# Gated experts: the sums over slots with tokens on the rows, and rows repeated by DMA

## The chip, the cores and the metric

One core of a Trainium2 chip runs the whole kernel. The metric is the device time of one execution in microseconds, the median of several. The core has five engines with a queue each: TensorE (PE in the profile; its weight loads are PEld), VectorE (DVE), ScalarE (ACT), GpSimd (POOL) and SyncE (SP), which issues the DMAs. Engines wait for each other by semaphores only, and each works through its queue in order.

## The reference, cut to what matters

The kernel is a decoder block of three stages, each with a residual and a layer norm. The change is in the second one:

```python
h = jax.nn.relu(jnp.einsum('edi,bsi->bsed', proj_in, x))        # 8 experts, D = 256, I = 128
o = jnp.einsum('eid,bsed->bsei', proj_out, h)
onehot = jax.nn.one_hot(ensembles, E, dtype=x.dtype)
gate = jnp.einsum('bks,bkse->bse', weights, onehot)             # sum over K = 64 slots
return jnp.einsum('bsei,bse->bsi', o, gate)
```

There are 128 sequences of 64 tokens. Every token has, for each of 64 slots, a weight and the number of one of eight experts; its gate for an expert is the sum of the weights of the slots that name that expert. The gate multiplies the expert's output, or, as here, its hidden layer. The logits of the third stage's router are made at the end of this stage.

## The kernel before

The gated stage (`gated_experts`) works on 16 chunks (NCH) of 512 tokens (CW), after some 20 us in which weights are loaded and split. A chunk is 16 units (U1): two halves of 128 hidden columns for each of eight experts. Float precision is kept by splitting operands into a high and a low part, so that each product is three matmuls. One unit goes through the engines so:

- `project` on TensorE (L881 to L883): three matmuls into one bank of `psH`.
- `gate` on VectorE (L1010), the gating instruction: relu of the bank times the gate row of the expert, `hg`.
- `high` on ScalarE (L935): the high part `hh`. Then the low part `hl = hg - hh`, on GpSimd (L820) for the units in `POOL1`, on VectorE (L1017) for the others, one unit after its gating instruction.
- `add` on TensorE (L899 to L901), three units later (`LAG1`): three matmuls that sum into `psOut`.

`hg`, `hh` and `hl` are rings of four units, and `psH` has two banks, so `project(u)` waits for the gating instruction of unit u - 2.

The gates come with the slots on the partitions. Per expert VectorE makes one mask of 512 columns (`mask`, L1029: weight where the number equals the expert); the 64 slots stand twice on the 128 partitions, with the weights' low part on one half and their high part on the other, made by two GpSimd instructions a chunk (L812, L814). A matmul with ones (L892) sums over the slots and gives the sum to all 128 partitions at once; ScalarE copies it to `gs` (L941). This runs two units ahead of the gating, in the same queues.

While a chunk runs, the chunk before is finished: its sum is copied (`oT`), transposed at unit 3 (`F oT`, L859), added to the residual at unit 4 (L1040, L1046 on VectorE), normalized (GpSimd L824 and L826 at unit 5, ScalarE L953 at units 7 and 8), transposed again at unit 9 (`F xT`), copied by ScalarE (`x2T`, `XTh`), split on GpSimd (L830), and used for the router's logits at unit 11 (`F rt`, L867). At units 12 to 14 VectorE makes the router's softmax and the two largest (L1058 to L1091). All of this is written out by hand: `step(u, place)` puts VectorE's small pieces between the gating instructions, and `GATED`, a `Plan`, says after which unit TensorE does a transpose and which of two spare banks it fills.

Of the kernel before, what the change touches and what calls it, by code (L numbers as in the profile page):

```python
# [15 lines left out]
P = 128  # L16
B = 128
L = 64
# [61 lines left out]
class Plan:  # L80
# [3 lines left out]
    def __init__(self, slots):  # L84
        self.slots = slots
        every = [n for s in slots for n in s]
        self.items = {"A": [n for n in every if n[0] == "A"], "F": [n for n in every if n[0] == "F"], "AF": every}
        assert len(every) % 2 == 0

    def at(self, c, name):  # L90

        a, f, af = (self.items[i] for i in ("A", "F", "AF"))
        if isinstance(c, int) and c <= 0:
            n = (c + 1) * len(a) + a.index(name)
            return n % 2, n // 2 + 1
        if isinstance(c, int) and c >= NCH - 1:
            n = 2 * len(a) + len(af) * (NCH - 2) + (c - NCH + 1) * len(f) + f.index(name)
            return n % 2, n // 2 + 1
        n = af.index(name)
        return n % 2, (c - 1) * (len(af) // 2) + len(a) + n // 2 + 1  # L100
# [9 lines left out]
def loads_of(c, par):  # L110

    return 16 * c + 32 - 16 * par
# [571 lines left out]
POOL1 = (1, 2, 4, 5, 7, 8, 11, 12, 13, 14, 15)  # L684
GATED = Plan([[], [], [], ["F oT"], [], [], [], [], [], ["F xT"], [], ["F rt"], [], [], [], ["F cT"]])
MASKS = 4
# [3 lines left out]
def gated_experts(nc, k, ctx_w, itok, w_in, w_out, wr):  # L690

    with ExitStack() as ctx:
        def sb(name, shape, dt=F32):
            return ctx.enter_context(nc.sbuf_tensor(name, shape, dt))
# [13 lines left out]
        ones = sb("ones", [P, P], F32R)  # L708
        wts, ids = sb("wts", [P, 2, CW]), sb("ids", [P, 2, CW], I32)
        whl = sb("whl", [P, 2, CW], F32R)  # L710
        wm = sb("wm", [P, MASKS, CW], F32R)
        lower = sb("lower", [P, 1])
        freeing = sb("freeing2", [1, 1])
        gs = sb("gs", [P, 2, CW])
# [16 lines left out]
        psH = [ps(f"psH{i}", [P, 512]) for i in range(2)]  # L731
        psG = [ps(f"psG{i}", [P, 512]) for i in range(2)]
# [11 lines left out]
        split = sem("gate_weights_split")  # L744
# [3 lines left out]
        spread = sem("gate_spread")  # L748
        gs_kept = sem("gate_in_sbuf")
# [22 lines left out]
        @block.sync  # L772
        def _(sp):
            def load(c, par):
                for src, dst in ((ctx_w, wts), (itok, ids)):
                    for half in range(2):
                        rows = dst[L * half:L * half + L, par].rearrange("k (b s) -> k b s", b=BC)
                        sp.dma_start(rows, src[bass.ds(BC * c, BC)].rearrange("b k s -> k b s")
                                     ).then_inc(gates_loaded[par], 16)
# [10 lines left out]
            for pair in range((NCH - 2) // 2):  # L790
                sp.wait_ge(masked, E1 * (2 * pair + 1))
                load(2 * pair + 2, 0)
                sp.wait_ge(masked, E1 * (2 * pair + 2))
                load(2 * pair + 3, 1)

        @block.gpsimd
        def _(pool):
            pool.memset(ones[:].bitcast(F32), 1.0).then_inc(consts, 1)
            pool.memset(pr0[:], BIG).then_inc(consts, 1)
            pool.memset(lower[:], 0.0).then_inc(consts, 1)  # L800
            pool.wait_ge(consts, 3)
            pool.memset(lower[L:2 * L], 1.0).then_inc(consts, 1)
            pool.wait_ge(consts, 4)
            own = Own(pool, own_p)

            def body(c, par, scores, prepare, finish):
                n = 1 - par
                if prepare:

                    pool.wait_ge(gates_loaded[n], 2 * loads_of(c + 1, n))  # L810
                    wait(pool, masked, E1 * c)
                    own.add(pool.tensor_scalar(whl[:, n], wts[:, n], lower[:, 0:1], None, ALU.mult))  # L812
                    own.settle()
                    pool.tensor_tensor(whl[:, n], wts[:, n], whl[:, n].bitcast(F32), ALU.subtract  # L814
                                       ).then_inc(split, 1)
                for u in range(U1):
                    if scores and u in POOL1:
                        wait(pool, added, U1 * c + u - 3)
                        pool.wait_ge(hi_made, U1 * c + u + 1)
                        pool.tensor_tensor(hl[:, u % 4], hg[:, u % 4], hh[:, u % 4].bitcast(F32), ALU.subtract  # L820
                                           ).then_inc(lo_made["gpsimd"], 1)
# [10 lines left out]
                if own.n:  # L832
                    own.restart()

            run_bodies(pool, body)
            pool.wait_ge(xl_kept, NCH)

        @block.tensor
        def _(pe):
            pe.wait_ge(consts, 2)  # L840
# [4 lines left out]
            def body(c, par, scores, prepare, finish):  # L845
# [6 lines left out]
                def item(name):  # L852
# [3 lines left out]
                    if name == "F oT":  # L856
                        pe.wait_ge(oT_kept, c)
                        for t in range(TC):
                            last = pe.transpose(bank[:, P * t:P * t + P], oT[:, P * t:P * t + P], ident[:])  # L859
                    elif name == "F xT":  # L860
# [16 lines left out]
                def project(u):  # L877
                    wait(pe, gated, U1 * c + u - 1)
                    chunk = bass.ds(c * CW, CW)
                    bank = psH[u % 2]  # L880
# [22 lines left out]
                for u in range(U1):  # L903
                    if scores:
                        project(u)
                    if u % 2 == 1 and (scores if u < U1 - 1 else prepare):
                        spread_gate(u)
# [8 lines left out]
        def _(act):  # L916
# [5 lines left out]
            def body(c, par, scores, prepare, finish):  # L922
# [14 lines left out]
                def keep_gate(u):  # L937
                    g = U1 // 2 * c + (u + 1) // 2
                    act.wait_ge(spread, g + 1)
                    wait(act, gated, 2 * g - 2)  # L940
                    act.copy(gs[:, (u + 1) // 2 % 2], psG[(u + 1) // 2 % 2][:]).then_inc(gs_kept, 1)  # L941

                for u in range(U1):
# [3 lines left out]
                    if u % 2 == 1 and (scores if u < U1 - 1 else prepare):  # L947
                        keep_gate(u)
                    if u in (7, 8) and finish:
# [5 lines left out]
                        last.then_inc(x2_made, 1)  # L955
                    if u == 10 and finish:
# [22 lines left out]
        def _(dve):  # L979
# [4 lines left out]
            dve.wait_ge(consts, 2)  # L984
# [8 lines left out]
            def body(c, par, scores, prepare, finish):  # L993
# [7 lines left out]
                def gate(u):  # L1001
                    g = U1 * c + u
                    if u % 2 == 0:
                        dve.wait_ge(gs_kept, U1 // 2 * c + u // 2 + 1)
# [5 lines left out]
                    stt(hg[:, u % 4], psH[u % 2][:], 0.0, gs[:, u // 2 % 2], ALU.max, ALU.mult).then_inc(gated, 1)  # L1010
# [11 lines left out]
                def mask(e):  # L1022

                    g, own_par = E1 * c + e, par if e < E1 else nxt
                    e %= E1
                    if e == 0:
                        dve.wait_ge(split, c + 2)
                    wait(dve, spread, g - MASKS + 1)
                    stt(wm[:, e % MASKS], ids[:, own_par], float(e), whl[:, own_par].bitcast(F32),  # L1029
                        ALU.is_equal, ALU.mult).then_inc(masked, 1)  # L1030

                def step(u, place):
                    at = (u, place)
                    if place == 2 and u % 2 == 1 and (scores if u < U1 - 4 else prepare):
                        mask((u + 3) // 2)
# [366 lines left out]
def setup(nc, ctx):  # L1402
    k = Kept()
    k.X = ctx.enter_context(nc.sbuf_tensor("X", [P, NCH * TC, D], F32))
    k.XTh = ctx.enter_context(nc.sbuf_tensor("XTh", [P, NCH * CW], F32R))
# [51 lines left out]
```

## Time and profile before

| | |
|---|---|
| median of 3 runs | 1464.19 us (1455.93 to 1466.03) |
| profiled execution | 1465.24 us, span 1463.4 us |
| busy share of the span | PE 86%, DVE 76%, ACT 58%, POOL 35% |
| mean granted TensorE clock | 0.934 |
| gated stage | from about 540 us to about 1,100 us |

The span is the time from the first to the last instruction. The busy shares are means over three stages with different limits, so they say little on the gated stage; the views below are taken from that stage. A granted clock of 1.00 is 2.4 GHz, 0.50 is 1.2 GHz, and a number between them is the mean over a stretch.

### The profile page before, as it was taken

The page shows a single profiled execution, that of the slowest core. Times are in us where ns is not written, and L with a number is a line of the kernel's source. Part 1 is how long each engine was busy: PE and PEld are TensorE (multiplying, and loading weights), DVE is VectorE, ACT ScalarE, POOL GpSimd, SP SyncE. Part 2 cuts the span into 40 slices and gives each one's busy share as a digit, 9 for nine tenths or more (in the row PEclk, how much of TensorE's full clock was granted, in tenths as well). Part 3 has the DMA queues.
Part 4 walks back from the last instruction along what each step waited for, and adds up shares of the span by engine and source line. Part 5 has one row for each costly group of instructions (what it writes and reads, how often), then busy time and mean ns, then how long its engine had stood idle before and what let it go on. Part 6 is the DMA issues. An engine that isn't in the chain of part 4 may idle for free. (4 is left out here: it accounts for less than half of the span.)

```text
span 1463.4 us, 27314 instructions
## 1 busy us (share of the span) xinstructions
PE 1255.9 (86%) x9815; PEld 911.6 (62%) x9842; DVE 1118.1 (76%) x2739; ACT 842.4 (58%) x1619; POOL 509.0 (35%) x458
## 2 busy tenths in 40 slices
PE   5888888888888837888898888888866999999996
PEld 2555666666666625666666666666644777777774
DVE  1688777877778737887888888888856888878885
ACT  3677777767777425545555545555544555555554
POOL 3011111111111124766667666567542222222222
PEclk9999999999999657999999999999987999999998
DMA  1000000000000011000000000000001000000001
GB/s 31 10 9 9 9 17 9 9 9 9 16 10 2 2 41 60 15 15 15 15 15 15 19 21 20 15 15 15 1 0 49 8 15 15 8 15 15 15 8 22
DMA packets 55222, 22.75 MB, mean 16 GB/s; under 512 B 35888, under 2 KB 54064, under 8 KB 55088
## 3 DMA queue, kind: packets, MB, share of 16 engines
q1 hardware_dynamic: 55088, 21.01, 5.9%
q8 instruction: 79, 1.29, 0.4%
q14 instruction: 55, 0.45, 0.1%
HBM read 16.80 MB, written 4.19 MB: 14 GB/s over the span
## 5 line engine op out<-in xcount | busy, mean ns | idle before, releaser
L820 POOL TENSOR_TENSOR hl<-hg,hh 128x512 fp32r<-128x512 f32 x176 | 248.0, 1416 | 188.3 <-ACT hh L935 151.0
L935 ACT CAST hh<-hg 128x512 fp32r<-128x512 f32 x256 | 158.6, 620 | 221.4 <-DVE hg L1010 221.3
L1010 DVE SCALAR_TENSOR_TENSOR hg<-psH,gs 128x512 f32<-128x512 f32 x256 | 171.0, 684 | 58.9 <-PE psH L883 56.5
L1302 ACT ACTIVATE sg<-psgate 128x512 f32<-128x512 f32 x144 | 85.8, 596 | 146.1 <-PE psup L1252 146.1
L1353 DVE TENSOR_TENSOR tu<-sg,psup 128x512 f32<-128x512 f32 x128 | 87.9, 686 | 63.7 <-ACT sg L1302 63.7
L1029 DVE SCALAR_TENSOR_TENSOR wm<-ids,whl 128x512 fp32r<-128x512 int32 x128 | 136.4, 1067 | 0.0
L1228 POOL TENSOR_TENSOR hl<-hg,hh 128x512 fp32r<-128x512 f32 x48 | 62.0, 1293 | 202.7 <-ACT hh L1309 202.7
L272 POOL TENSOR_TENSOR rstd<-vare,minus_half 128x4 f32<-128x4 f32 x16 | 16.3, 1018 | 334.2 <-DVE vare L645 334.2
L881 PE MATMUL psH<-XTh,Wih 128*128 128x512 f32 x256 | 114.4, 447 | 20.1 <-DVE hg L1010 19.3
L406 PE MATMUL psP<-ident,PR 128*128 128x128 f32 x512 | 93.1, 310 | 42.6 <-ACT PR L504 42.6
L420 PEld LDWEIGHTS psO<-VB,PT 128*64 128x64 f32 x2048 | 77.3, 142 | 58.7 <-ACT PT L498 30.1
L498 ACT COPY PT<-psP 128x512 f32<-128x512 f32 x128 | 74.7, 584 | 64.2 <-PE psP L406 64.2
L899 PE MATMUL psOut<-hh,Woh 128*128 128x512 f32 x256 | 104.5, 408 | 8.1 <-POOL hl L820 8.1
L882 PE MATMUL psH<-XTl,Wih 128*128 128x512 f32 x256 | 105.2, 411 | 0.0
L883 PE MATMUL psH<-XTh,Wil 128*128 128x512 f32 x256 | 104.1, 407 | 0.0
L901 PE MATMUL psOut<-hl,Woh 128*128 128x512 f32 x256 | 103.8, 406 | 0.0
L558 DVE TENSOR_REDUCE nmax<-psS 128x8 f32<-128x512 f32 x128 | 87.3, 682 | 21.3 <-PE psS L395 21.2
L900 PE MATMUL psOut<-hh,Wol 128*128 128x512 f32 x256 | 103.6, 405 | 0.0
L420 PE MATMUL psO<-VB,PT 128*64 128x18 f32 x2048 | 89.5, 217 | 10.9 <-DVE O L571 10.9
L504 ACT ACTIVATE PR<-PR 128x512 f32<-128x512 f32 x128 | 80.8, 631 | 30.2 <-DVE PR L563 30.2
L892 PE MATMUL psG<-wm,ones 128*128 128x512 f32 x128 | 55.3, 432 | 49.1 <-DVE wm L1029 48.8
L406 PEld LDWEIGHTS psP<-ident,PR 128*128 128x128 f32 x512 | 59.5, 152 | 56.3 <-ACT PR L504 51.8
(215 smaller groups left out, 3250.4 us busy)
## 6 DMA issues: line engine op xcount, KB each, us to landing
xin<-in_x SPq DMA_DIRECT2D x32, 128.0 KB, 2.8
wts<-in_ctx SPq DMA_DIRECT2D x32, 128.0 KB, 3.0
ids<-in_itok_BxS2xS SPq DMA_DIRECT2D x32, 128.0 KB, 3.1
out<-x3s SPq DMA_DIRECT2D x32, 128.0 KB, 2.4
hg<-in_w_in SPq DMA_DIRECT2D x4, 256.0 KB, 4.2
hg<-in_w_out SPq DMA_DIRECT2D x4, 256.0 KB, 4.2
hg<-in_w_up SPq DMA_DIRECT2D x2, 192.0 KB, 3.0
hg<-in_w_down SPq DMA_DIRECT2D x2, 192.0 KB, 3.3
```

The lines of the kernel that those rows point to most:

```text
L406: last = pe.transpose(psP[:, q], PR[:, (u - 1) % 2, 2 * q:2 * q + 2, :].rearrange("p a l -> p (a l)"), ident[:])
L420: last = pe.matmul(psO[L * b2:L * b2 + L, 18 * (4 * jp + q):18 * (4 * jp + q + 1)], PT[:, v % 2, q, L * b2:L * b2 + L], VB[:, vp, 2 * t + ...
L820: pool.tensor_tensor(hl[:, u % 4], hg[:, u % 4], hh[:, u % 4].bitcast(F32), ALU.subtract).then_inc(lo_made["gpsimd"], 1)
L881: pe.matmul(bank[:], Wih[:, u], XTh[:, chunk], start=True, stop=False)
L882: pe.matmul(bank[:], Wih[:, u], XTl[:, chunk], start=False, stop=False)
L883: pe.matmul(bank[:], Wil[:, u], XTh[:, chunk], start=False, stop=True).then_inc(hidden, 1)
L899: pe.matmul(o[:], Woh[:, v], hh[:, n], start=(v == 0), stop=False)
L900: pe.matmul(o[:], Wol[:, v], hh[:, n], start=False, stop=False)
L901: pe.matmul(o[:], Woh[:, v], hl[:, n], start=False, stop=(v == U1 - 1)).then_inc(added, 1)
L935: act.copy(hh[:, u % 4], hg[:, u % 4]).then_inc(hi_made, 1)
L1010: stt(hg[:, u % 4], psH[u % 2][:], 0.0, gs[:, u // 2 % 2], ALU.max, ALU.mult).then_inc(gated, 1)
L1029: stt(wm[:, e % MASKS], ids[:, own_par], float(e), whl[:, own_par].bitcast(F32), ALU.is_equal, ALU.mult).then_inc(masked, 1)
```

## The change

Weights and expert numbers now lie with the tokens on the partitions and the 64 slots along the row (they come transposed from the host). ScalarE makes the expert numbers of the next chunk floats. VectorE makes eight masks of 256 columns (four tiles of 64 slots) and two sums over the slots, each over four masks, for the next chunk: masks at units 0 to 7, sums at units 4 and 8. TensorE transposes the sums at unit 10 (`A gT`), ScalarE copies the eight rows, and SyncE stores them to memory and loads each row back to all 128 partitions. The matmuls with ones, ScalarE's copies of the gates and GpSimd's two preparations go. The banks that they used go to `psH`, which now has four. GpSimd has the low parts of units 0 to 8, 11 and 14, VectorE those of 9, 10, 12, 13 and 15 (before: 0, 3, 6, 9, 10).

```diff
-POOL1 = (1, 2, 4, 5, 7, 8, 11, 12, 13, 14, 15)
-GATED = Plan([[], [], [], ["F oT"], [], [], [], [], [], ["F xT"], [], ["F rt"], [], [], [], ["F cT"]])
-MASKS = 4
+GATED = Plan([[], [], [], ["F oT"], [], [], [], [], [], ["F xT"], ["A gT"], ["F rt"], [], [], [], ["F cT"]])
+POOL1 = (0, 1, 2, 3, 4, 5, 6, 7, 8, 11, 14)
+HELD = 4
+HALF = E1 // 2
+PICKS = E1 + 2
...
-        psH = [ps(f"psH{i}", [P, 512]) for i in range(2)]
-        psG = [ps(f"psG{i}", [P, 512]) for i in range(2)]
+        psH = [ps(f"psH{i}", [P, 512]) for i in range(HELD)]
...
+            def spread_gates(c):
+
+                m = c + 1
+                b, n = GATED.at(c, "A gT")
+                sp.wait_ge(emptied[b], n)
+                if m >= 1:
+                    for e in range(E1):
+                        sp.wait_ge(spread[e], 16 * m)
+                sp.dma_start(k.gate_rows[:], GT[:]).then_inc(GT_stored, 16)
+                sp.wait_ge(GT_stored, 16 * m + 16)
+                for e in range(E1):
+                    wait(sp, gated, U1 * c + 2 * e + 2)
+                    sp.dma_start(gs[:, e], k.gate_rows[e].partition_broadcast(P)).then_inc(spread[e], 16)
...
-                    pool.wait_ge(gates_loaded[n], 2 * loads_of(c + 1, n))
-                    wait(pool, masked, E1 * c)
-                    own.add(pool.tensor_scalar(whl[:, n], wts[:, n], lower[:, 0:1], None, ALU.mult))
-                    own.settle()
-                    pool.tensor_tensor(whl[:, n], wts[:, n], whl[:, n].bitcast(F32), ALU.subtract
-                                       ).then_inc(split, 1)
...
-                    wait(pe, gated, U1 * c + u - 1)
+                    wait(pe, gated, U1 * c + u - HELD + 1)
...
-                def spread_gate(u):
-
-                    e = (u + 1) // 2
-                    g = E1 * c + e
-                    e %= E1
-                    pe.wait_ge(masked, g + 1)
-                    wait(pe, gs_kept, g - 1)
-                    pe.matmul(psG[e % 2][:], ones[:], wm[:, e % MASKS], start=True, stop=True).then_inc(spread, 1)
...
+                    if u == 0 and prepare:
+                        act.wait_ge(gates_loaded[nxt], 2 * loads_of(c + 1, nxt))
+                        wait(act, masked, PICKS * (c + 1))
+                        act.copy(idsf[:], ids[:, nxt]).then_inc(ids_made, 1)
+                    if u == 10 and prepare:
+                        wait(act, GT_stored, 16 * (c + 1))
+                        bank, done = copied("A gT")
+                        act.copy(GT[:], bank[0:E1]).then_inc(done, 1)
...
                 def mask(e):
 
-                    g, own_par = E1 * c + e, par if e < E1 else nxt
-                    e %= E1
-                    if e == 0:
-                        dve.wait_ge(split, c + 2)
-                    wait(dve, spread, g - MASKS + 1)
-                    stt(wm[:, e % MASKS], ids[:, own_par], float(e), whl[:, own_par].bitcast(F32),
-                        ALU.is_equal, ALU.mult).then_inc(masked, 1)
+                    dve.wait_ge(ids_made, c + 2)
+                    done = PICKS * (c + 1)
+                    wait(dve, masked, done if e < HALF else done + HALF + 1)
+                    stt(wm[:, :, e % HALF], idsf[:], float(e), wts[:, nxt], ALU.is_equal, ALU.mult
+                        ).then_inc(masked, 1)
+
+                def total(half):
+
+                    dve.wait_ge(masked, PICKS * (c + 1) + (HALF + 1) * half + HALF)
+                    if half == 0 and c >= 0:
+                        b, n = GATED.at(c - 1, "A gT")
+                        dve.wait_ge(emptied[b], n)
+                    dve.reduce_sum(G[:, :, HALF * half:HALF * half + HALF], wm[:], axis=X_AXIS).then_inc(masked, 1)
 
                 def step(u, place):
                     at = (u, place)
-                    if place == 2 and u % 2 == 1 and (scores if u < U1 - 4 else prepare):
-                        mask((u + 3) // 2)
+                    if place == 2 and prepare and u in (HALF, E1):
+                        total(u // HALF - 1)
+                    if place == 2 and prepare and u < E1:
+                        mask(u)
```

VectorE's queue around units 4 and 5 (`hg` is a gating instruction, `y` the residual, `wm` a mask, `stats` and `mv` the norm's statistics, `G` a sum over slots), before:

```order
L1010 SCALAR_TENSOR_TENSOR hg<-psH,gs 128x512
L1040 TENSOR_TENSOR y<-aux,X 128x512
L1017 TENSOR_TENSOR hl<-hg,hh 128x512
L1046 BN_STATS stats<-y 128x6 x4
L1010 SCALAR_TENSOR_TENSOR hg<-psH,gs 128x512
L1050 BN_AGGR mv<-stats 128x2 x4
L1029 SCALAR_TENSOR_TENSOR wm<-ids,whl 128x512
```

and after:

```order
L997 SCALAR_TENSOR_TENSOR hg<-psH,gs 128x512
L1035 TENSOR_TENSOR y<-aux,X 128x512
L1023 TENSOR_REDUCE G<-wm 128x4x4
L1014 SCALAR_TENSOR_TENSOR wm<-idsf,wts 128x4x64
L1041 BN_STATS stats<-y 128x6 x4
L997 SCALAR_TENSOR_TENSOR hg<-psH,gs 128x512
L1045 BN_AGGR mv<-stats 128x2 x4
L1014 SCALAR_TENSOR_TENSOR wm<-idsf,wts 128x4x64
```

The low part of unit 3 has left VectorE, and a sum and a mask stand between the residual and its statistics.

VectorE's queue at unit 13, inside the router (`mx8b` and `pr` are its maxima and probabilities), before:

```order
L1077 MAX mx8b<-pr 128x8 x4
L1080 MATCH_REPLACE pr<-mx8b,pr 128x22 x4
L1029 SCALAR_TENSOR_TENSOR wm<-ids,whl 128x512
L1083 SCALAR_TENSOR_TENSOR cw<-pr 128x64
L1085 CAST cw<-cw 128x4x16
```

and after:

```order
L1072 MAX mx8b<-pr 128x8 x4
L1075 MATCH_REPLACE pr<-mx8b,pr 128x22 x4
L1004 TENSOR_TENSOR hl<-hg,hh 128x512
L1078 SCALAR_TENSOR_TENSOR cw<-pr 128x64
L1080 CAST cw<-cw 128x4x16
```

A mask has gone from there and the low part of unit 12 has come.

ScalarE's queue from unit 8 to unit 10 (`x2s` is the normalized tile, `x2T` its transpose, `hh` a high part), before:

```order
L953 ACTIVATE x2s<-y,shift,rstd 128x128 x2
L935 CAST hh<-hg 128x512
L941 COPY gs<-psG 128x512
L935 CAST hh<-hg 128x512
L959 COPY x2T<-aux 128x512
L962 CAST XTh<-x2T 128x512
```

and after:

```order
L932 ACTIVATE x2s<-y,shift,rstd 128x128 x2
L922 CAST hh<-hg 128x512 x2
L942 COPY GT<-aux 8x512
L946 COPY x2T<-aux 128x512
L949 CAST XTh<-x2T 128x512
```

The copy of the transposed sums now stands ahead of that of the normalized tile.

## Rows read from the trace of the kernel before

**Rows 1.** Busy us (and instructions) by engine in three stretches; clock, DMA share, GB/s last:

```profile
540.00:560.00 20.00, 0.31 (x1) 0.34 (x2) 10.66 (x12) 4.94 (x8) 5.73 (x5) 0.50 0.59 158
880.00:920.00 40.00, 35.69 (x141) 26.54 (x142) 31.80 (x73) 20.41 (x39) 25.75 (x20) 0.87 0.06 14
960.00:1000.00 40.00, 34.93 (x154) 25.82 (x154) 34.85 (x80) 20.40 (x40) 26.52 (x21) 1.00 0.06 14
```

**Rows 2.** TensorE in time, in the same round:

```profile
963.18 0.40 PE L882 MATMUL psH<-XTl,Wih 128*128 128x512 f32 x1
963.41 0.40 PE L883 MATMUL psH<-XTh,Wil 128*128 128x512 f32 x1
...
982.61 0.50 PE L892 MATMUL psG<-wm,ones 128*128 128x512 f32 x1 [1.64 <-DVE wm L1029]
```

**Rows 3.** TensorE in time: start us, us, engine, line; transposes of the finished sum:

```profile
590.44 0.66 PE L859 MATMUL aux<-ident,oT 128*128 128x128 f32 x4
...
692.97 0.63 PE L859 MATMUL aux<-ident,oT 128*128 128x128 f32 x4 [0.64 <-ACT oT L946]
...
724.33 0.63 PE L859 MATMUL aux<-ident,oT 128*128 128x128 f32 x4 [0.27 <-ACT oT L946]
...
1056.66 0.63 PE L859 MATMUL aux<-ident,oT 128*128 128x128 f32 x4 [0.62 <-ACT oT L946]
```

**Rows 4.** VectorE in time, one round: start us, us, what ended idle time:

```profile
963.52 0.68 DVE L1010 SCALAR_TENSOR_TENSOR hg<-psH,gs 128x512 f32<-128x512 f32 x1
...
967.68 0.69 DVE L1017 TENSOR_TENSOR hl<-hg,hh 128x512 fp32r<-128x512 f32 x1 [0.16 <-ACT hh L935]
968.29 0.68 DVE L1029 SCALAR_TENSOR_TENSOR wm<-ids,whl 128x512 fp32r<-128x512 int32 x1
...
974.67 1.78 DVE L1029 SCALAR_TENSOR_TENSOR wm<-ids,whl 128x512 fp32r<-128x512 int32 x1
...
976.50 0.67 DVE L1010 SCALAR_TENSOR_TENSOR hg<-psH,gs 128x512 f32<-128x512 f32 x1
...
980.94 1.62 DVE L1029 SCALAR_TENSOR_TENSOR wm<-ids,whl 128x512 fp32r<-128x512 int32 x1
...
985.35 0.69 DVE L1010 SCALAR_TENSOR_TENSOR hg<-psH,gs 128x512 f32<-128x512 f32 x1
...
995.13 0.86 DVE L1046 BATCH_NORM_STATS2 stats<-y 128x6 f32<-128x128 f32 x4
995.92 0.67 DVE L1010 SCALAR_TENSOR_TENSOR hg<-psH,gs 128x512 f32<-128x512 f32 x1
```

**Rows 5.** GpSimd in time, in the same round:

```profile
974.60 1.30 POOL L820 TENSOR_TENSOR hl<-hg,hh 128x512 fp32r<-128x512 f32 x1 [0.40 <-ACT hh L935]
```

**Rows 6.** Groups in 559:1081: busy us, mean ns | idle before, who ended it:

```profile
L820 POOL TENSOR_TENSOR hl<-hg,hh 128x512 fp32r<-128x512 f32 x174 | 245.5, 1417 | 185.9 <-ACT hh L935 148.7 <-PE psOut L901 37.1
...
L1010 DVE SCALAR_TENSOR_TENSOR hg<-psH,gs 128x512 f32<-128x512 f32 x256 | 171.0, 684 | 58.9 <-PE psH L883 56.5 <-POOL hl L820 1.2
...
L1029 DVE SCALAR_TENSOR_TENSOR wm<-ids,whl 128x512 fp32r<-128x512 int32 x128 | 136.4, 1067 | 0.0
...
L941 ACT COPY gs<-psG 128x512 f32<-128x512 f32 x128 | 74.5, 582 | 22.5 <-PE psG L892 22.3
```

**Rows 7.** Groups of VectorE's reductions in the first stage: busy us, mean ns | idle:

```profile
L558 DVE TENSOR_REDUCE nmax<-psS 128x8 f32<-128x512 f32 x128 | 87.3, 682 | 21.3 <-PE psS L395 21.2
...
L559 DVE TENSOR_REDUCE smax<-psS 128x8 f32<-128x280 f32 x128 | 56.1, 438 | 0.0
```

**Rows 8.** VectorE in time, at the start of the gated stage:

```profile
558.86 1.29 DVE L1029 SCALAR_TENSOR_TENSOR wm<-ids,whl 128x512 fp32r<-128x512 int32 x2
561.84 0.69 DVE L1010 SCALAR_TENSOR_TENSOR hg<-psH,gs 128x512 f32<-128x512 f32 x1 [1.69 <-PE psH L883]
```

**Rows 9.** DMA issues by target: count, KB each, median us to landing:

```profile
hg<-in_w_in SPq DMA_DIRECT2D x4, 256.0 KB, 4.2
...
Wq<-in_L_attn_Wq SPq DMA_DIRECT2D x1, 64.0 KB, 1.9
```

More of the change, by code:

```diff
@@ L87, in __init__ @@
         self.items = {"A": [n for n in every if n[0] == "A"], "F": [n for n in every if n[0] == "F"], "AF": every}
-        assert len(every) % 2 == 0
     def at(self, c, name):
         a, f, af = (self.items[i] for i in ("A", "F", "AF"))
-        if isinstance(c, int) and c <= 0:
+        if c <= 0:
             n = (c + 1) * len(a) + a.index(name)
-            return n % 2, n // 2 + 1
-        if isinstance(c, int) and c >= NCH - 1:
+        elif c >= NCH - 1:
             n = 2 * len(a) + len(af) * (NCH - 2) + (c - NCH + 1) * len(f) + f.index(name)
-            return n % 2, n // 2 + 1
-        n = af.index(name)
-        return n % 2, (c - 1) * (len(af) // 2) + len(a) + n // 2 + 1
+        else:
+            n = 2 * len(a) + len(af) * (c - 1) + af.index(name)
+        return n % 2, n // 2 + 1
     def now(self, u, prepare, finish):
@@ L706, in gated_experts @@
         identb = sb("identb", [P, P], BF16)
[L708 to L712, printed above, removed]
+        wts, ids = sb("wts", [P, 2, TC, L]), sb("ids", [P, 2, TC, L], I32)
+        idsf = sb("idsf", [P, TC, L])
+        wm = sb("wm", [P, TC, HALF, L])
+        G = sb("G", [P, TC, E1])
+        GT = sb("GT", [E1, CW])
         freeing = sb("freeing2", [1, 1])
-        gs = sb("gs", [P, 2, CW])
+        gs = sb("gs", [P, E1, CW])
         hg = sb("hg", [P, 4, CW])
@@ L743, in gated_experts @@
         masked = sem("gates_masked")
-        split = sem("gate_weights_split")
+        GT_stored = sem("gates_stored")
+        ids_made = sem("expert_numbers_as_float")
+        spread = [sem(f"gate{e}_spread") for e in range(E1)]
         filled = [sem(f"aux{i}_filled") for i in range(2)]
@@ L747, in gated_experts @@
         hidden = sem("hidden_filled")
-        spread = sem("gate_spread")
-        gs_kept = sem("gate_in_sbuf")
         gated = sem("hidden_gated")
@@ L775, in load @@
                 for src, dst in ((ctx_w, wts), (itok, ids)):
[L776 to L779, printed above, removed]
+                    tokens = src[bass.ds(BC * c, BC)].rearrange("(t b) s k -> b s t k", b=2)
+                    for b2 in range(2):
+                        sp.dma_start(dst[L * b2:L * b2 + L, par], tokens[b2]).then_inc(gates_loaded[par], 16)
+            def spread_gates(c):
[10 more added lines that the diff above has]
+                    sp.dma_start(gs[:, e], k.gate_rows[e].partition_broadcast(P)).then_inc(spread[e], 16)
             load(0, 0)
@@ L788, in _ @@
             sp.dma_start(Wr[:], wr).then_inc(loaded, 16)
[L790 to L794, printed above, removed]
+            for c in range(-1, NCH - 1):
+                if c >= 0 and c + 2 < NCH:
+                    sp.wait_ge(masked, PICKS * (c + 1))
+                    load(c + 2, c % 2)
+                spread_gates(c)
         @block.gpsimd
         def _(pool):
-            pool.memset(ones[:].bitcast(F32), 1.0).then_inc(consts, 1)
             pool.memset(pr0[:], BIG).then_inc(consts, 1)
[L800 to L804, printed above, removed]
-            def body(c, par, scores, prepare, finish):
-                n = 1 - par
-                if prepare:
-                    pool.wait_ge(gates_loaded[n], 2 * loads_of(c + 1, n))
-                    wait(pool, masked, E1 * c)
-                    own.add(pool.tensor_scalar(whl[:, n], wts[:, n], lower[:, 0:1], None, ALU.mult))
-                    own.settle()
-                    pool.tensor_tensor(whl[:, n], wts[:, n], whl[:, n].bitcast(F32), ALU.subtract
-                                       ).then_inc(split, 1)
+            def body(c, par, scores, prepare, finish):
                 for u in range(U1):
@@ L831, in body @@
                                            ).then_inc(xl_kept, 1)
-                if own.n:
-                    own.restart()
             run_bodies(pool, body)
@@ L839, in _ @@
         def _(pe):
-            pe.wait_ge(consts, 2)
             pe.wait_ge(spread_consts, 2)
@@ L859, in item @@
                             last = pe.transpose(bank[:, P * t:P * t + P], oT[:, P * t:P * t + P], ident[:])
+                    elif name == "A gT":
+                        pe.wait_ge(masked, PICKS * (c + 2))
+                        for t in range(TC):
+                            last = pe.transpose(bank[0:E1, P * t:P * t + P], G[:, t], ident[:])
                     elif name == "F xT":
@@ L877, in project @@
                 def project(u):
-                    wait(pe, gated, U1 * c + u - 1)
+                    wait(pe, gated, U1 * c + u - HELD + 1)
                     chunk = bass.ds(c * CW, CW)
-                    bank = psH[u % 2]
+                    bank = psH[u % HELD]
                     pe.matmul(bank[:], Wih[:, u], XTh[:, chunk], start=True, stop=False)
@@ L905, in body @@
                         project(u)
-                    if u % 2 == 1 and (scores if u < U1 - 1 else prepare):
-                        spread_gate(u)
                     if (scores and u >= LAG1) or (u < LAG1 and finish):
@@ L935, in high @@
                     act.copy(hh[:, u % 4], hg[:, u % 4]).then_inc(hi_made, 1)
[L937 to L941, printed above, removed]
                 for u in range(U1):
@@ L946, in body @@
                         act.copy(oT[:], psO[prv][:]).then_inc(oT_kept, 1)
-                    if u % 2 == 1 and (scores if u < U1 - 1 else prepare):
-                        keep_gate(u)
                     if u in (7, 8) and finish:
@@ L983, in _ @@
             dve.memset(CWT[:], 0.0).then_inc(spread_consts, 1)
-            dve.wait_ge(consts, 2)
+            dve.wait_ge(consts, 1)
             dve.tensor_copy(identb[:], ident[:]).then_inc(spread_consts, 1)
@@ L1003, in gate @@
                     if u % 2 == 0:
-                        dve.wait_ge(gs_kept, U1 // 2 * c + u // 2 + 1)
+                        dve.wait_ge(spread[u // 2], 16 * (c + 1))
                     if u >= 4:
@@ L1009, in gate @@
                     dve.wait_ge(hidden, g + 1)
-                    stt(hg[:, u % 4], psH[u % 2][:], 0.0, gs[:, u // 2 % 2], ALU.max, ALU.mult).then_inc(gated, 1)
+                    stt(hg[:, u % 4], psH[u % HELD][:], 0.0, gs[:, u // 2], ALU.max, ALU.mult).then_inc(gated, 1)
                 def low(u):
@@ L1404, in setup @@
     k.X = ctx.enter_context(nc.sbuf_tensor("X", [P, NCH * TC, D], F32))
+    k.gate_rows = nc.dram_tensor("gate_rows", (E1, CW), F32, kind="Internal").ap()
     k.XTh = ctx.enter_context(nc.sbuf_tensor("XTh", [P, NCH * CW], F32R))
@@ L1438 @@
     v = {name: np.asarray(value) for name, value in inputs.items()}
+    for name in ("ctx_512", "itok_BxS2xS_0_7"):
+        v[name] = v[name].transpose(0, 2, 1)
     v["w_in"] = v.pop("L0_xattn_proj_in").transpose(2, 0, 1).reshape(D, U1, P)
```

## The prediction

> **What bounds the kernel now.** I read the busy time by stretch first, then the groups of instructions of the gated stage, then the order of time on VectorE, TensorE and GpSimd inside one round of its loop. The change touches the gated stage alone, which lies between about 540 us and 1,100 us. In a stretch of 40 us at full clock TensorE is busy 34.9 us and VectorE 34.9 us, ScalarE and GpSimd far less [rows 1]: no engine is full, two are near it.
>
> TensorE is not the floor. Its 512-column matmuls start every 0.23 us (963.18 to 963.41) [rows 2], so the 96 of a chunk need 22.1 us and the eight that spread the gate weights 1.8 us more. A chunk takes longer: the transposes of the finished sum stand once in each round, and from the first to the last of those shown lie 14 rounds, 33.3 us each; one round at undisturbed clock is 31.4 us (692.97 to 724.33) [rows 3].
>
> What sets the round is a chain that goes through VectorE's queue. I cut it at three gating instructions of one round, unit 5, unit 12 and the next unit 0 [rows 4]: 963.52 to 976.50 is 13.0 us, to 985.35 8.85 us, to the next unit 5 at 995.92 10.6 us, together 32.4 us, all at full clock (960 to 1000) [rows 1]. TensorE has its longest gap inside the second leg, 1.64 us for a mask [rows 2].
>
> The masks are dear because of GpSimd. A free one takes 0.68 us (968.29). The one at 974.67 takes 1.78 us, having been issued just after GpSimd began a 1.30 us subtraction [rows 4, 5]. The mean of all 128 is 1.07 us [rows 6].
>
> The difference between 33.3 us and the undisturbed rounds (31.4 to 32.4 us, middle 31.9) is clock. In 880 to 920 us the granted clock is 0.87, in 960 to 1000 us 1.00 [rows 1]. The loss is 1.4 us a round.
>
> **The change, part by part.**
>
> *VectorE's work is moved, not reduced.* A 512-column reduction takes 0.68 us and a 280-column one 0.44 us [rows 7], so a column costs 1.04 ns. That makes a mask of 256 columns 0.41 us and a sum of 1,024 columns 1.21 us, both estimates. Eight masks and two sums are 5.7 us a chunk; eight free masks of before are 5.4 us. What matters is where they stand.
>
> *Leg unit 12 to unit 0 (8.85 us).* It loses the mask of 1.62 us at 980.94, among the router's small steps, and a free one of 0.68 us; it gains the low parts of units 12 and 13, which leave GpSimd's list, at 0.61 us each (967.68 to 968.29) [rows 4]. The exp on ScalarE that VectorE waits for stays. Bounds: -1.7 us (the low parts fill waits) to +0.5 us (both find GpSimd busy). I take -1.0.
>
> *Leg unit 0 to unit 5 (10.6 us).* It loses two masks and two low parts (2.6 us free) and gains five short masks, a sum and one low part (3.9 us). Against this +1.3 us stands the wait for the projection, 56.5 us in all, 3.5 a chunk [rows 6]: with four banks instead of two TensorE runs further ahead. But GpSimd now has the low part of every unit from 0 to 8, at 1.42 us a piece [rows 6]. Without any wait the leg holds about 8 us of VectorE work: five gating instructions and one low part at 0.61, five masks at about 0.4, the sum at 1.2, 0.6 for the residual, a 512-column pass like the others, and 0.8 for its statistics (995.13 to 995.92) [rows 4]. If each of the five masks waits the 1.1 us that separates 1.78 from 0.68, it is 13.5 us. So -2.6 to +2.9; I take +0.4, nearer to the row of the leg itself, because a mask issued right after its gating instruction meets only the rest of GpSimd's previous one.
>
> *Leg unit 5 to unit 12 (13.0 us).* It loses four masks, the last of which (1.78 us) stands right ahead of unit 12. It gains three short masks and the second sum, early in the leg, where the chain runs through GpSimd's reciprocal root and ScalarE's normalization and not through VectorE. New in the chain are four transposes of the gate sums on TensorE at unit 10, about 0.6 us as for the four already there [rows 3], and ScalarE's copy of them (0.58 us as for the gate copies that go [rows 6]), which stands ahead of its copy of the normalized tile and of the high part of unit 10. That makes the low part of unit 10 late, until GpSimd has its low part of the whole tile in hand (1.3 us). Bounds: -1.8 us (the mask's time simply goes) to +1.8 us (0.6 + 0.6 + half of GpSimd's 1.3). I take 0.
>
> Together -0.6 us a round. The eight spreading matmuls, the eight copies on ScalarE and GpSimd's two preparations per chunk are worth nothing here: none stands in a leg once its mask is gone. If a leg shrinks to TensorE's time they are what is left to gain. I leave the clock's 1.4 us a round as it is, as the largest idle stretch, unit 12 to unit 15, stays: add of unit 12 now waits for a low part that follows the router's maxima. 14 rounds: -8.4 us.
>
> *The start.* Now the first gating instruction comes 3.0 us after the first mask [rows 8]. After the change lie between them: eight masks and two sums (5.7 us), the transposes at half clock (about 1.1), a copy (0.58), the store of the eight rows, and the first repeated row. For the store I take 1.9 us, the smallest landing shown for a like transfer, for the repeated row of 256 KB the 4.2 us of a 256 KB weight piece [rows 9]: 13.5 us, so +10.5. Against it: four units projected instead of two, -2; and half the bytes of the first mask loads. These fall from 1 MB to 0.5 MB, at 158 GB/s [rows 1] up to 3.3 us sooner for the weights queued behind them on SyncE; I take -2.5. Sum +6, bounds +2 to +12.
>
> *The end.* The last chunk prepares nothing, and all its masks are gone: -3 us (0 to -5).
>
> *Repeated rows.* They start after unit 10 and are wanted at the next unit 0, 8.85 us and two units later. A store and a first row take 6.1 us, so they are covered. Each later row has two units more. Without that cover every chunk would begin up to 6.1 us late. On SyncE the loads for later masks now queue behind the rows, but are wanted a whole chunk later: nothing.
>
> **Sum:** -8.4 + 6 - 3 = -5.4 us against the profiled execution's 1465.24 us: 1459.8. That execution is 1.05 us above the median of the three runs, so I predict 1459 us.
>
> **The rivals.**
>
> *The chain shortens.* Short masks slip in before GpSimd asks, and unit 12 comes as soon as its projection: unit 5 to 12 -0.8, unit 12 to 0 -1.0, unit 0 to 5 -1.0, that is -2.8 us a round, -39 + 3 = -36: 1428 us. For it: each mask follows its gating instruction directly, whereas the low part of the same unit must wait for ScalarE's copy first. Against it: the subtraction of the unit before, 1.42 us, is still running if units come every 1.5 us.
>
> *Masks that always find GpSimd at work* (slower). The mask at 974.67 waited for the whole of a subtraction [rows 4, 5], and that wait does not shrink with the mask. If all five in the leg do so, it takes +2.9 instead of +0.4; -0.6 + 2.5 = +1.9 us a round, +27 + 3 = +30: 1494 us. From 11.6 us for the leg on (+1.0 against the other legs' -1.0) the round is no shorter than before. The Trainium skill (SBUF — State Buffer, "Who interferes with whom") states the same: VectorE and GpSimd share a port pair as an exclusive lock, whoever starts second blocks fully, and a VectorE instruction with two SBUF inputs contends where a reduction does not. By that rule halving the masks saves nothing of a wait; the trace agrees with its 1.78 against 0.68 us.
>
> *Repeated rows in a queue* (slower). If the eight rows do not overlap, eight times 4.2 us and a store of 1.9 us are 35.5 us, longer than a round: 2.2 x 15 + 3, about 1500 us. Against it: at 158 GB/s [rows 1] eight rows of 256 KB need 13.3 us.
>
> *The clock.* A second gap, where unit 5's low part waits behind VectorE's pile at unit 4 (residual, sum, mask, statistics), could lower the clock a second time: +1.4 us a round, 1479 us.
>
> That the change does not do what it says I exclude: the order shows the moves.
>
> **How the numbers follow.** The measurement can't tell less than 1%, 14.6 us, from no change. My forecast has 0.46, of which 0.05 lies beyond 1% faster and 0.04 beyond 1% slower. The shorter chain has 0.33, all faster; the masks 0.10, the queue 0.06, the clock 0.05, all slower. Faster 0.38, same 0.37, slower 0.25. The range runs from 1418 us (the shorter chain, with 10 us of its own bounds) to 1490 us (the clock, and the masks nearly in full); the forecast's own range is 1445 to 1477.
>
> **What would show it.** Right: rounds of 32 to 33.5 us; the first gating instruction some 13 us after the first mask; sums near 1.2 us; masks of which about half take much over 0.41 us; the leg of the router near 7.8 us. Wrong: a leg from unit 0 to unit 5 under 9.5 us or over 12; gating instructions that wait for a repeated row; a mean granted clock of the stage well off 0.95.

## The result: 1.2% faster, and the profile after

The changed kernel takes 1444.35 us (1443.40 to 1445.34, four runs), the kernel before, run beside it, 1463.36 us: a ratio of 0.988 with a 95% interval of 0.984 to 0.992. I had forecast 1459 us, no change that can be told, with a range of 1445 to 1477 us for that forecast; the measured time lies just below it. The profiled execution has a span of 1442.3 us, 21.1 us less than before.

Busy times of the page of the changed kernel, by engine, with the share of the span:

```profile
PE 1223.8 (85%) x9751; PEld 885.2 (61%) x9778; DVE 1087.2 (75%) x2771; ACT 793.4 (55%) x1523; POOL 441.6 (31%) x423
```

Groups of instructions in its gated stage (busy us, mean ns | idle before, what ended it), which answer to [rows 6]:

```profile
L817 POOL TENSOR_TENSOR hl<-hg,hh 128x512 fp32r<-128x512 f32 x176 | 234.7, 1337 | 211.2 <-ACT hh L922 210.4 <-issue 0.2
L997 DVE SCALAR_TENSOR_TENSOR hg<-psH,gs 128x512 f32<-128x512 f32 x256 | 173.6, 682 | 56.7 <-PE psH L881 49.9 <-DMA gs<-gate_rows 6.4
...
L1014 DVE SCALAR_TENSOR_TENSOR wm<-idsf,wts 128x256 f32<-128x256 f32 x128 | 91.9, 722 | 1.9
...
L1023 DVE TENSOR_REDUCE G<-wm 128x16 f32<-128x1024 f32 x32 | 38.6, 1207 | 0.1
```

A sum takes 1.21 us, as estimated; a mask 0.72 us in the mean, although 0.41 us is its free length. VectorE waits for a repeated row once only, 6.4 us at the very start. Everywhere else the rows are there in time.

The transposes of the finished sum on TensorE, in time, answer to [rows 3]:

```profile
597.06 0.63 PE L853 MATMUL aux<-ident,oT 128*128 128x128 f32 x4 [0.19 <-ACT oT L927]
...
628.39 0.63 PE L853 MATMUL aux<-ident,oT 128*128 128x128 f32 x4 [0.86 <-ACT oT L927]
...
1037.24 0.63 PE L853 MATMUL aux<-ident,oT 128*128 128x128 f32 x4
...
1064.42 0.63 PE L853 MATMUL aux<-ident,oT 128*128 128x128 f32 x4 [0.77 <-ACT oT L927]
```

This accounts for the whole difference. The first transpose is 6.6 us later than before, and 14 rounds take 31.44 us each instead of 33.30, -26.0 us. The last interval is 27.2 us; before it was 29.2, from 1056.66 to a transpose at 1085.86. What follows differs by 0.4 us: 6.6 - 26.0 - 2.0 + 0.4 = -21.0.

VectorE in one round of the changed kernel, in time, answers to [rows 4]:

```profile
943.74 1.39 DVE L1014 SCALAR_TENSOR_TENSOR wm<-idsf,wts 128x256 f32<-128x256 f32 x1
...
949.28 0.67 DVE L997 SCALAR_TENSOR_TENSOR hg<-psH,gs 128x512 f32<-128x512 f32 x1
...
962.00 0.68 DVE L997 SCALAR_TENSOR_TENSOR hg<-psH,gs 128x512 f32<-128x512 f32 x1
...
966.33 0.68 DVE L1004 TENSOR_TENSOR hl<-hg,hh 128x512 fp32r<-128x512 f32 x1
...
969.14 1.28 DVE L997 SCALAR_TENSOR_TENSOR hg<-psH,gs 128x512 f32<-128x512 f32 x2
...
980.63 0.67 DVE L997 SCALAR_TENSOR_TENSOR hg<-psH,gs 128x512 f32<-128x512 f32 x1
```

Unit 5 (949.28) to unit 12 (962.00) is 12.7 us. To unit 0, the second of the pair at 969.14 (0.60 us after it), it is 7.7 us; to the next unit 5 it is 10.9 us. I had put 13.0, 7.85 and 11.0. So the legs came out nearly as worked out. Together they are 31.35 us, where they were 32.4 us before at full clock [rows 4]: -1.05 us a round, and I had taken -0.6. What came on top is the clock. Busy times and, third from the end, the granted clock in 600 to 1040 us, of the kernel before

```profile
600.00:1040.00 440.00, 388.04 (x1650) 288.07 (x1649) 369.39 (x829) 236.10 (x456) 283.60 (x212) 0.95 0.07 16
```

and of the changed one:

```profile
600.00:1040.00 440.00, 376.89 (x1681) 277.31 (x1680) 360.67 (x906) 203.81 (x391) 241.71 (x196) 0.99 0.24 75
```

0.95 to 0.99. In stretches of 2 us each, the clock that is missing (1 minus the granted clock, times the 2 us) sums to 20.5 us before and to 5.1 us after.

What that cost shows in the two legs from unit 12 to the next unit 5. Before, they take 19.4 to 19.5 us in all five rounds in which the clock did not fall to 1.2 GHz there (19.42 us in [rows 4]) and up to 22.5 us in the nine in which it did, as here, with a granted clock of 0.85 in 907 to 930 us; the first row is unit 12, the second unit 5:

```profile
907.32 0.67 DVE L1010 SCALAR_TENSOR_TENSOR hg<-psH,gs 128x512 f32<-128x512 f32 x1
...
929.86 0.67 DVE L1010 SCALAR_TENSOR_TENSOR hg<-psH,gs 128x512 f32<-128x512 f32 x1
```

The leg from unit 5 to unit 12 is 13.0 us in every round. So an undisturbed round of the kernel before takes 32.4 us, and the clock cost 0.9 us of the mean of 33.3 us, not the 1.4 us of the prediction. That figure came from rounds cut at the transposes: the three rounds of 31.4 us there each follow one with a lowered clock, whose own transposes came late. In the changed kernel the clock fell in three of 14 rounds; undisturbed ones take 31.3 us, so it costs 0.1 us of 31.44.

### The profile page after: what moved, and what is told of

Read it like the earlier page. It is cut to its first block and busy times, and to the rows that moved or that the text cites. A ratio compares the mean times of both kernels' runs of the same rounds, so it can differ in the third digit from the quotient of the medians.

```text
span 1442.3 us, 27193 instructions
## 1 busy us (share of the span) xinstructions
PE 1223.8 (85%) x9751; PEld 885.2 (61%) x9778; DVE 1087.2 (75%) x2771; ACT 793.4 (55%) x1523; POOL 441.6 (31%) x423
## 5 line engine op out<-in xcount | busy, mean ns | idle before, releaser
L817 POOL TENSOR_TENSOR hl<-hg,hh 128x512 fp32r<-128x512 f32 x176 | 234.7, 1337 | 211.2 <-ACT hh L922 210.4
L922 ACT CAST hh<-hg 128x512 fp32r<-128x512 f32 x256 | 155.3, 617 | 222.0 <-DVE hg L997 219.6
L888 PE MATMUL psOut<-hh,Woh 128*128 128x512 f32 x256 | 110.3, 431 | 57.3 <-POOL hl L817 34.5
L1223 POOL TENSOR_TENSOR hl<-hg,hh 128x512 fp32r<-128x512 f32 x48 | 62.0, 1292 | 203.3 <-ACT hh L1304 203.3
L879 PE MATMUL psH<-XTh,Wih 128*128 128x512 f32 x256 | 110.0, 430 | 0.0
L888 PEld LDWEIGHTS psOut<-hh,Woh 128*128 128x128 f32 x256 | 49.1, 192 | 93.3 <-POOL hl L817 52.2
L556 DVE TENSOR_REDUCE nmax<-psS 128x8 f32<-128x512 f32 x128 | 87.3, 682 | 21.1 <-PE psS L393 20.9
L418 PE MATMUL psO<-VB,PT 128*64 128x18 f32 x2048 | 89.6, 217 | 10.9 <-DVE O L569 10.9
L1014 DVE SCALAR_TENSOR_TENSOR wm<-idsf,wts 128x256 f32<-128x256 f32 x128 | 91.9, 722 | 1.9
```

Of the source, the lines that this page charges most:

```text
L418: last = pe.matmul(psO[L * b2:L * b2 + L, 18 * (4 * jp + q):18 * (4 * jp + q + 1)], PT[:, v % 2, q, L * b2:L * b2 + L], VB[:, vp, 2 * t + ...
L879: pe.matmul(bank[:], Wih[:, u], XTh[:, chunk], start=True, stop=False)
L888: pe.matmul(o[:], Woh[:, v], hh[:, n], start=(v == 0), stop=False)
L922: act.copy(hh[:, u % 4], hg[:, u % 4]).then_inc(hi_made, 1)
```

## The experiments

My theory after the result: the clock was lost before because a mask in the router, which TensorE's spreading matmul waited for, added to TensorE's idle time there, and any change that takes it out keeps the clock. The rival: the four banks keep TensorE fed.

**Two banks.**

```diff
-HELD = 4
+HELD = 2
```

> The changed kernel with two projection banks instead of four (two banks stand unused). Theory A, the clock is spared because no mask that TensorE waits for stands in the router any more: TensorE's gap there stays near 1.5 us, the clock stays, rounds of 31.3 to 32 us, 1444 to 1454 us. Theory B, four banks carry TensorE over VectorE's late stretches and so keep the clock: rounds of 32.5 to 33.5 us with a lowered clock in half of them, 1460 to 1475 us.

1442.58 us, ratio 0.988 (0.986 to 0.991), rounds of 31.4 us, granted clock

```profile
600.00:1040.00 440.00, 379.00 (x1687) 272.02 (x1686) 365.03 (x908) 204.22 (x392) 243.93 (x197) 1.00 0.24 75
```

The four banks are worth nothing. The rival falls. One part of theory A missed too: TensorE's gap did not stay near 1.5 us. With two banks it waits twice instead, 0.54 us for a gating instruction and 0.70 us for the low part, and the clock fell in none of the 14 rounds.

**The kernel before, with the router's mask made earlier.**

```diff
-                    if place == 2 and u % 2 == 1 and (scores if u < U1 - 4 else prepare):
-                        mask((u + 3) // 2)
+                    if place == 2 and (u % 2 == 1 and u < 10 or u == 10) and scores:
+                        mask((u + 4) // 2)
+                    if place == 2 and u in (11, 15) and prepare:
+                        mask(8 if u == 11 else 9)
```

> The kernel before with the mask of unit 13 taken out of the router's steps: the masks of units 11 and 13 are made at units 10 and 11, all else as before. Theory A: TensorE's gap of 1.6 us in the router goes, the lowered clock with it, rounds of 31 to 32 us instead of 33.3, 1432 to 1448 us although nothing else of the change is there. Theory B (banks): only the leg from unit 12 to unit 0 gets some 1 us shorter, the leg before it up to 0.7 us longer, and the clock still falls: 1455 to 1464 us.

1447.34 us, ratio 0.991 (0.989 to 0.993): most of the whole change's gain, from the place of two masks, one of which leaves the router. TensorE's gaps in the router of one round, and the stage's clock:

```profile
961.26 0.50 PE L881 MATMUL psH<-XTh,Wih 128*128 128x512 f32 x1 [0.86 <-DVE hg L1010]
964.40 0.38 PE L872 MATMUL aux<-identb,cw 128*48 128x128 bf16 x4 [1.24 <-DVE cw L1093]
```

```profile
600.00:1040.00 440.00, 382.70 (x1714) 288.03 (x1713) 381.32 (x867) 243.43 (x470) 304.88 (x219) 1.00 0.07 16
```

The gap of 1.64 us for a mask [rows 2] has gone, and one of 1.24 us for the router's result shows instead. The clock fell in none of the 14 rounds. They take 31.9 us, 1.4 us less than 33.3, but not all of that is the clock. VectorE's gating instructions of unit 12, unit 0, unit 5 and the next unit 12 in one round:

```profile
957.77 0.67 DVE L1010 SCALAR_TENSOR_TENSOR hg<-psH,gs 128x512 f32<-128x512 f32 x1
...
966.03 0.69 DVE L1010 SCALAR_TENSOR_TENSOR hg<-psH,gs 128x512 f32<-128x512 f32 x1
...
976.59 0.67 DVE L1010 SCALAR_TENSOR_TENSOR hg<-psH,gs 128x512 f32<-128x512 f32 x1
...
989.67 0.68 DVE L1010 SCALAR_TENSOR_TENSOR hg<-psH,gs 128x512 f32<-128x512 f32 x1
```

The leg from unit 12 to unit 0 is 8.3 us instead of 8.85 at full clock, the other two are 10.6 and 13.1 us. So 32.4 - 31.9 = 0.5 us a round is the chain, which no longer goes through the mask in the router, and 33.3 - 32.4 = 0.9 us the clock. Both needed nothing else of the change. This is an improvement of the old kernel by moving two calls.

**A delay put back into the router of the changed kernel.**

```diff
                     elif at == (13, 2):
+                        dve.reduce_sum(scratch[:], Wih[:, 0:11].bitcast(F32), axis=X_AXIS)
                         own.settle()
```

> The changed kernel with one reduction of 1,408 columns (1.6 us on VectorE, one input, nobody uses its result) put among the router's steps of unit 13, where the mask stood before. Theory A: TensorE waits 1.6 us longer for the router, a gap of about 3 us in which the clock is lost again: 1.6 us a round for the chain and 1 to 2 us for the clock, 1482 to 1500 us. Without a part of the clock: 1.6 us in each of 15 rounds at most, 1460 to 1469 us, granted clock of the stage as in the changed kernel.

1477.16 us, ratio 1.012 (1.010 to 1.014), rounds of 33.5 us in the mean. TensorE in the router of one round, and the clock:

```profile
988.97 0.50 PE L889 MATMUL psOut<-hh,Woh 128*128 128x512 f32 x1 [1.50 <-DVE hl L1005]
991.60 0.38 PE L871 MATMUL aux<-identb,cw 128*48 128x128 bf16 x4 [1.68 <-DVE cw L1088]
```

```profile
600.00:1040.00 440.00, 367.60 (x1582) 272.35 (x1580) 358.10 (x875) 191.10 (x366) 226.09 (x185) 0.95 0.23 70
```

The clock falls again, as the theory says, in 12 of 14 rounds: two gaps of 1.50 and 1.68 us follow each other, and the missing clock sums to 22.2 us. Its price is smaller: the two rounds without a fall take 32.9 us, 1.6 us more than in the changed kernel, which is the reduction itself. That leaves 0.6 us a round for the clock, where it was 0.9 in the kernel before. Both numbers expected missed, the measured one lies between. So idle time of TensorE in the router does bring the clock down. That any change keeps the clock which takes the mask out says too much: the changed kernel still loses it in three of 14 rounds.

**The same delay with two banks** asks whether four banks absorb the slow clock (edit: both of the above).

> The kernel with the 1.6 us reduction in the router, with two projection banks instead of four. With four, its rounds were 33.4 us: 2.0 us longer, of which 1.6 us is the reduction itself, although TensorE's clock was lowered as much as in the kernel before. If four banks absorb a lowered clock: rounds of 34 to 34.8 us, 1485 to 1500 us. If the lowered clock falls where TensorE is not on the chain in any case: 33.2 to 33.7 us, 1473 to 1481 us.

1474.50 us, ratio 1.009 (1.006 to 1.011), rounds of 32.9 us without a fall of the clock and up to 33.7 us with one, 33.4 us in the mean: 0.5 us a round for the clock with two banks, 0.6 with four. Four banks do not absorb it. Why a lowered clock costs this kernel two thirds of what it cost before is left open; that it falls where VectorE and GpSimd set the pace (units 0 to 4) is only argued.

**Masks that do not wait for GpSimd.**

```diff
-                    stt(wm[:, :, e % HALF], idsf[:], float(e), wts[:, nxt], ALU.is_equal, ALU.mult
-                        ).then_inc(masked, 1)
+                    dve.reduce_sum(made[:, e], wts[:, nxt], axis=X_AXIS).then_inc(masked, 1)
```

> The changed kernel with every mask replaced by a reduction of the same 256 columns that reads one input only; the gates are then not those of the reference. It costs the same 0.41 us but does not wait for GpSimd, and GpSimd not for it. If the masks' waits (mean 0.72 us against 0.41) are on the chain: eight waits of 0.3 us, rounds some 1 to 2 us shorter, 1415 to 1430 us. If other waits take their place (VectorE then waits for the projection instead): rounds unchanged within 0.4 us, 1438 to 1446 us.

1432.34 us, ratio 0.981 (0.979 to 0.984), undisturbed rounds of 30.2 us. The reductions of the same 256 columns:

```profile
L1016 DVE TENSOR_REDUCE made<-wts 128x4 f32<-128x256 f32 x128 | 51.8, 408 | 1.9
```

0.41 us each instead of 0.72. Eight waits of 0.31 us are 2.5 us, and 1.1 us of it was on the chain. The measured time lies between the two expectations, 2 us from the first. Here the clock fell in five of 14 rounds, which take 1.3 us more than the others, 6.7 us in all, although TensorE's gap in the router is 1.50 us as in the changed kernel; without these falls the first expectation would have been met.

**Real masks without the wait.** If both operands in SBUF are the reason, one of them in PSUM cures it; two banks are free.

```diff
-HELD = 4
+HELD = 2
...
-        idsf = sb("idsf", [P, TC, L])
...
+        idsf = ps("idsf", [P, TC, L])
```

> The changed kernel with two projection banks, and the expert numbers as floats in a third bank of PSUM instead of SBUF, so that a mask reads one operand from each. If the masks' waits come from both operands being in SBUF while GpSimd works: masks of 0.4 us throughout, rounds near the 30.2 to 30.8 us of the kernel with one-input reductions, 1428 to 1436 us. If any two-operand mask waits for GpSimd, or an operand from PSUM costs as much more: 1440 to 1446 us.

1426.89 us, ratio 0.976 (0.973 to 0.979), rounds of 30.2 us. The masks:

```profile
L1014 DVE SCALAR_TENSOR_TENSOR wm<-idsf,wts 128x256 f32<-128x256 f32 x128 | 52.6, 415 | 1.7
```

The same instruction with an operand in PSUM takes 0.42 us while GpSimd works. So the waits come from the place of the operands. They go over no semaphore: a wait lies inside the time of the instruction, and VectorE was idle for only 1.9 us in all before the 128 masks of the changed kernel. Two banks alone gave 1442.58 us. The 5.5 us to the kernel with one-input reductions are no more than its falls of the clock cost; here there is none. The Trainium skill (SBUF — State Buffer, "Who interferes with whom") says that a VectorE instruction with at most one SBUF input, outside the two-port modes, does not contend with GpSimd; the trace agrees, 0.415 against 0.722 us.

**The low part of unit 12 on GpSimd.**

```diff
-POOL1 = (0, 1, 2, 3, 4, 5, 6, 7, 8, 11, 14)
+POOL1 = (0, 1, 2, 3, 4, 5, 6, 7, 8, 11, 12, 14)
```

> The changed kernel with the low part of unit 12 moved from VectorE to GpSimd. TensorE's add of unit 12 waits 1.50 us for it behind the router's maxima. If the chain goes through VectorE's queue there: 0.6 us less a round, TensorE's gap gone or under 0.6 us, 1433 to 1437 us. If GpSimd's subtraction then holds up the router's two-input steps on VectorE, or the chain goes on through the router's result alone: 1441 to 1448 us.

1437.43 us, ratio 0.983 (0.981 to 0.986), rounds of 31.0 us, 0.4 us less where the first expectation had 0.6. TensorE in the router:

```profile
961.54 0.38 PE L870 MATMUL aux<-identb,cw 128*48 128x128 bf16 x4 [1.55 <-DVE cw L1086]
```

The wait for the low part has gone, but a gap of 1.55 us for the router's result stands in its place, which the first expectation did not allow for: TensorE's idle time moved, VectorE's queue is what got shorter.

**The start.** The changed kernel's first masks, sums and gating instruction on VectorE:

```profile
556.42 1.43 DVE L1014 SCALAR_TENSOR_TENSOR wm<-idsf,wts 128x256 f32<-128x256 f32 x4
...
560.67 1.22 DVE L1023 TENSOR_REDUCE G<-wm 128x16 f32<-128x1024 f32 x1
568.31 0.69 DVE L997 SCALAR_TENSOR_TENSOR hg<-psH,gs 128x512 f32<-128x512 f32 x1 [6.42 <-DMA gs<-gate_rows]
```

and SyncE's issues of the store and of the eight rows:

```profile
563.69 0.35 SPq L787 DMA_DIRECT2D gate_rows<-GT  x1
565.18 3.66 SPq L791 DMA_DIRECT2D gs<-gate_rows  x8
```

11.9 us lie between the first mask and the first gating instruction. The experiment puts the first chunk's masks, sums, transposes and copy ahead of the splitting of the weights, on each engine; on VectorE:

```diff
+            body(-1, 1, scores=False, prepare=True, finish=False)
             for n, (w, i) in enumerate(pieces):
                 tiles = slice(PIECE * i, PIECE * (i + 1))
                 dve.wait_ge(w_hi, n + 1)
...
-            run_bodies(dve, body)
+            run_bodies(dve, body, first=False)
```

> The changed kernel with the first chunk's masks, sums, transposes and copy put ahead of the splitting of the weights on each engine. Rounds stay at 31.4 us. If the start costs what lies between the first mask and the first gating instruction (11.9 us, of which before had 3.0): first gating instruction near 560 us instead of 568.3, 1434 to 1439 us. If the weights' splitting is held up as much by it: 1441 to 1446 us.

1433.98 us, ratio 0.981 (0.978 to 0.983), rounds as before. VectorE at the start:

```profile
542.84 1.09 DVE L1015 SCALAR_TENSOR_TENSOR wm<-idsf,wts 128x256 f32<-128x256 f32 x3
...
558.17 0.69 DVE L998 SCALAR_TENSOR_TENSOR hg<-psH,gs 128x512 f32<-128x512 f32 x1 [2.30 <-DMA gs<-gate_rows]
```

The first gating instruction comes 10.1 us earlier and takes the kernel with it: the start was wholly on the chain.

**All three, and two of them.** The first kernel has the edits of the operand in PSUM, of the start and of unit 12 together, the second those of PSUM and the start.

> The changed kernel with all three: expert numbers in PSUM with two projection banks, the first chunk's gates ahead of the weights' splitting, and the low part of unit 12 on GpSimd. If the gains lie on one chain in different legs they add up: -17.5, -10.4 and -6.9 us against the changed kernel, 1408 to 1414 us. If the low part of unit 12 only filled time that the masks' waits left (or the other way round): 1415 to 1419 us.

> The same without the move of unit 12's low part. If the gains add up: 1415 to 1420 us, that is 7 us above the one with it; if the move is worth nothing beside the other two: equal to it within 2 us.

With all three: 1412.97 us, ratio 0.966 (0.964 to 0.968), rounds of 29.9 us; without the move of unit 12: 1416.87 us, ratio 0.969 (0.966 to 0.972), rounds of 30.2 us. PSUM and the start add up. The move is worth 3.9 us beside them instead of 6.9: between the two expectations. The first is the best version found, 3.4% under the kernel before.

## Why the prediction was wrong about no change, point by point

- **What bounds the kernel** held: a chain through VectorE's queue, with neither TensorE nor VectorE full.
- **VectorE's work is moved, not reduced** held: sums of 1.21 us, masks of 0.41 us when free.
- **Unit 12 to unit 0**, -1.0 taken: 8.85 to 7.7 us, -1.1 at full clock.
- **Unit 0 to unit 5**, +0.4 taken: 10.6 to 10.9 us, +0.3. The masks' waits are real, 58 of the 120 that stand singly took over 0.6 us. The changed kernel without them is 12 to 17.5 us faster.
- **Unit 5 to unit 12**, 0 taken: 13.0 to 12.7 us. What of it the masks gave and what the transposes took is not shown. With the leg from unit 12 to unit 0 it makes the legs -1.05 us a round instead of -0.6.
- **The clock**, 0 taken: this is the step that failed. I put its cost at 1.4 us a round and left it as it was, as "the largest idle stretch, unit 12 to unit 15, stays". The cost was 0.9 us: my own three legs at full clock make 32.4 us, not the 31.9 us that I took for an undisturbed round. And the stretch shrank. Before, TensorE had 0.78 and 1.64 us of idle time close together in the router's units; after, one gap:

```profile
967.06 0.50 PE L888 MATMUL psOut<-hh,Woh 128*128 128x512 f32 x1 [1.50 <-DVE hl L1004]
```

With it the lowered clock went from 20.5 to 5.1 us. The old kernel with its masks moved lost none, and a delay put back into the changed one brought the falls back. Of the -26 us in 14 rounds about -11 are this step (0.9 to 0.1 us a round) and -15 the legs, of which -8.4 were forecast.
- **The start**, +6 taken: +6.6. The total is luck, as the parts differed and cancelled. From the first mask to the first gating instruction it is 11.9 us, not 13.5: the first mask came 2.4 us sooner as taken; the store was followed by the rows after 1.5 us, not 1.9, and the first row landed after 3.1, not 4.2; two units projected ahead saved no more than a trifle, since the first gating instruction is 6.5 us late and the first transpose 6.6.
- **The end**, -3 taken: -2.0.
- **Repeated rows** were covered in every chunk but the first.
- **The rivals.** The shorter chain did not come about by its mechanism, as the masks do wait. The masks' waits did not grow to the price of that rival either: its leg would have been 13.5 us, and was 10.9. No queue of rows, no second fall of the clock.
- **The signs.** Of those named for a wrong forecast one came, a granted clock of the stage of 0.99 instead of 0.95 (a gating instruction waited for a repeated row at the start alone, as taken). Of those named for a right one, the sums, the masks and the router's leg came; rounds of 31.4 us and a start of 11.9 us lie below what was named.

The sum with the clock's term at -0.8 us a round instead of 0 would have been -16.6 us; with the legs as measured too, -22.9 us, against -21.1 measured.

## What to carry to other kernels

Look at TensorE's gaps where the granted clock falls, and ask of a change first whether it takes an instruction out of such a gap: moving two masks was worth most of a rewrite. Price a lowered clock by legs that are equal in all undisturbed rounds: cut at the transposes, such rounds here took 31.4 or 32.4 us. Try to keep one operand of VectorE's two-input instructions in PSUM where GpSimd works beside them: here a mask went from 0.72 to 0.42 us. A stage that now prepares its first chunk through memory pays that way once in full; put it ahead of other starting work.

## What I had not expected of the hardware

- Idle time of 0.86 and 1.24 us in the router's units never brought the clock down, 1.50 us in 3 of 14 rounds (in 5 of 14 with one-input reductions), 0.78 and 1.64 us in 9, and 1.50 and 1.68 us in 12. Why it does so in some rounds and not in others that look alike is open.
- As much lowered clock (20.5 and 22.2 us missing over the stage) cost 0.9 us a round in one kernel and 0.6 us in the other. In the kernel before, a round with a fall took from nothing to 3 us longer than one without.
- 2 MB of repeated rows a chunk, 75 GB/s against 16 before, did not lengthen VectorE's gating instruction: 682 ns, before 684.
